# Loading the projection biases inside the projection phase instead of in a block of instructions of their own

## The diff under test

The two loads move from the block of their own to the head of SyncE's part in the projection phase. ScalarE and VectorE wait for both loads there, after the split of the weights and ahead of the first operation that uses a bias. The separate block is gone; tiles, semaphore and all arithmetic stay as they are.

```diff
 def projection_phase(core, tag, q, k, v, v_cols, cols, q_scale, next_raw, qk_bias=None, v_bias=None, v_out=None,
-                     k_cols=D, ahead=None):
+                     k_cols=D, ahead=None, bias_load=None, bias_in=None):
...
             @block.sync
             def _(e):
+                if bias_load is not None:
+                    bias_load(e)
                 e.wait_ge(w_ready, n_split)
                 core.load_raw(e, next_raw)
...
             @block.scalar
             def _(e):
                 act_split()
+                if bias_in is not None:
+                    e.wait_ge(bias_in, 32)
                 n = 0
...
                 dve_split()
                 if ahead is not None:
                     ahead.fill(e)
+                if bias_in is not None:
+                    e.wait_ge(bias_in, 32)
                 n = nv = 0
...
-            bqk, bv = load_biases(core, big, "l1_bqk", "l1_bv")
+            bqk, bv, bias_load, bias_in = bias_tiles(core, big, "l1_bqk", "l1_bv")
             projection_phase(core, "l1p", q, k, v, D, 768, 1.0, [("l1_wo", 512)], qk_bias=bqk, v_bias=bv,
-                             v_out=lambda part, b, kt: v[part][:, b * TPB + kt, :])
+                             v_out=lambda part, b, kt: v[part][:, b * TPB + kt, :], bias_load=bias_load, bias_in=bias_in)
...
-def load_biases(core, big, qk_name, v_name):
+def bias_tiles(core, big, qk_name, v_name):
 
     bqk = big.sb("bqk", [P, 4])
     bv = big.sb("bv", [P, D])
     done = big.sem("bias_in")
-    with core.nc.Block() as block:
-        @block.sync
-        def _(e):
-            e.dma_start(bqk[:], core.arrays[qk_name]).then_inc(done, 16)
-            e.dma_start(bv[:], core.arrays[v_name].partition_broadcast(P)).then_inc(done, 16)
-            e.wait_ge(done, 32)
-    return bqk, bv
+
+    def load(e):
+        e.dma_start(bqk[:], core.arrays[qk_name]).then_inc(done, 16)
+        e.dma_start(bv[:], core.arrays[v_name].partition_broadcast(P)).then_inc(done, 16)
+
+    return bqk, bv, load, done
```

## What the kernel has to compute

```python
def _L1_attn_ref(hidden_states, w_qkv, b_qkv, w_out, b_out):
    qkv = jnp.einsum('bsh,oh->bso', hidden_states, w_qkv) + b_qkv
    q, k, v = jnp.split(qkv, 3, axis=-1)
    scores = jnp.einsum('bqh,bkh->bqk', q, k) / scaling
    probs = jax.nn.softmax(scores, axis=-1)
    context = jnp.einsum('bqk,bkh->bqh', probs, v)
    out = jnp.einsum('bsh,oh->bso', context, w_out) + b_out
    return out
```

## Baseline

| what | value |
| --- | --- |
| median of 3 runs | 1906.2 us (1904.95 to 1908.39) |
| profiled execution | 1907.21 us, span 1906.0 us |
| TensorE busy over the span | 1670.2 us (88%) |
| VectorE, ScalarE, GpSimd busy | 1299.0, 917.1, 459.1 us |
| TensorE idle just before the first matmul of l1p | 10.5 us |
| granted TensorE clock, 560 to 572 us | 1.00 |
| granted TensorE clock, 581.00 to 585.60 us (10 matmuls) | 0.50 |
| granted TensorE clock, 585.60 to 590.00 us (24 matmuls) | 0.97 |

### Profiler output for the unedited kernel

One profiled execution on the slowest core, in us unless ns is written; L12 is line 12 of the kernel. 1 busy time (PEld: TensorE's weight loads), 2 busy tenths in 40 slices (PEclk: granted clock), 3 DMA queues, 4 the chain that ended last, 5 costly groups with the idle time before them and its releaser, 6 DMA issues. The chain is left out here.

```text
span 1906.0 us, 29265 instructions
## 1 busy us (share of the span) xinstructions
PE 1670.2 (88%) x9846; PEld 1080.2 (57%) x9846; DVE 1299.0 (68%) x2445; ACT 917.1 (48%) x2021; POOL 459.1 (24%) x714
## 2 busy tenths in 40 slices
PE   6899999995997889999999379899879958868997
PEld 5344444444886777656666264344458836648886
DVE  4899999957665673566655468899764425655676
ACT  2477878764542342223333246677643346733221
POOL 1210000004140121772222352000041363441001
PEclk9799999997998898999999697999989979985999
DMA  6231111111000009342121234322100049931000
GB/s 204 54 99 40 34 34 42 34 37 50 1 1 9 1 34 356 125 53 79 62 64 46 90 128 103 94 59 59 64 26 1 1 54 93 91 36 65 12 15 20
DMA packets 141374, 117.65 MB, mean 62 GB/s; under 512 B 90458, under 2 KB 111978, under 8 KB 139308
## 3 DMA queue, kind: packets, MB, share of 16 engines
q1 hardware_dynamic: 130284, 94.25, 19.9%
q0 software_dynamic: 10944, 21.54, 4.7%
HBM read 74.44 MB, written 41.29 MB: 61 GB/s over the span
## 5 line engine op out<-in xcount | busy, mean ns | idle before, releaser
L632 DVE TENSOR_REDUCE l_MX_s<-l0a_SM 128x2 f32<-128x1024 f32 x256 | 303.6, 1221 | 20.0 <-PE l0a_SM L621 19.6
L698 ACT ACTIVATE l0a_PT<-l0a_ST 128x512 f32<-128x512 f32 x512 | 271.7, 603 | 91.2 <-PE l0a_ST L690 91.1
L698 ACT ACTIVATE l2a_PT<-l2a_ST 128x512 f32<-128x512 f32 x256 | 137.6, 600 | 64.1 <-PE l2a_ST L690 63.2
L632 DVE TENSOR_REDUCE l2x_MX_s<-l2a_SM 128x2 f32<-128x1024 f32 x128 | 150.7, 1220 | 22.6 <-PE l2a_SM L621 22.5
L690 PE MATMUL l0a_ST<-l_QA_s,l_KA_s 50*128 50x512 f32 x512 | 145.6, 431 | 0.6 <-ACT l0a_PT L698 0.6
L1428 PE MATMUL l1e_UG<-l1e_wall_s,l1e_XTb_s 128*128 x312 | 140.5, 593 | 0.5 <-ACT l1e_XTb_s L1513 0.5
L711 PE MATMUL l0a_PV<-l0a_PT,l_VA_s 128*32 128x512 f32 x1024 | 138.0, 610 | 3.0 <-ACT l0a_PT L698 0.4
L621 PE MATMUL l0a_SM<-l_KA_s,l_QA_s 48*128 48x512 f32 x512 | 135.6, 492 | 5.3 <-DVE l_MX_s L632 4.5
L1521 DVE TENSOR_TENSOR l1e_H_s<-l1e_SU_s,l1e_UG 128x512 f32<-128x512 f32 x55 | 37.8, 687 | 125.1 <-PE l1e_UG L1428 125.1
L690 PEld LDWEIGHTS l0a_ST<-l_QA_s,l_KA_s 50*128 50x128 f32 x512 | 70.1, 189 | 75.6 <-ACT l0a_PT L698 40.2
L621 PEld LDWEIGHTS l0a_SM<-l_KA_s,l_QA_s 48*128 48x128 f32 x512 | 52.9, 191 | 91.7 <-issue 53.9
(11 more groups left out here) (497 smaller groups left out, 4322.5 us busy)
## 6 DMA issues: line engine op xcount, KB each, us to landing
l1e_wall_s<-l_w SPq DMA_DIRECT2D x8, 1536.0 KB, 18.9
l_QA_s<-l_Qs SPq DMA_DIRECT2D x64, 96.0 KB, 2.3
l_KA_s<-l_Ks SPq DMA_DIRECT2D x128, 48.0 KB
l2x_QA_s<-l_Qs SPq DMA_DIRECT2D x192, 32.0 KB, 1.8
l_gathered<-l1e_zero_s SPq DMA_DIRECT2D x1, 4992.0 KB, 17.3
l1e_Xg_s<-l_gathered SPq DMA_DIRECT2D x39, 128.0 KB, 2.1
l_O_s<-l_results SPq DMA_DIRECT2D x16, 256.0 KB, 3.3
l2x_KA_s<-l_Ks SPq DMA_DIRECT2D x64, 64.0 KB, 1.9
```

The lines of the kernel that those rows point to most:

```text
L632: e.tensor_reduce(to, SM[:, number["max", u, i] % 2], AXX, ALU.max).then_inc(mx_done, 1)
L698: e.activation(PT[:, (u * NS + s) % 4, a, :], ST[:, n % 3, :], ACT.Exp).then_inc(exp_done, 1)
```

## Expected

The prediction took a serial hand-over, no busy engine, as the bound where the change acts; 5.5 us off 1906.2 us gave 1900.7 us, with the new waits at no cost and the clock term left out; range 1897.5 to 1903.5 us.

## Timing with the edit

Change in run time: -0.39%.

| | before | after |
| --- | --- | --- |
| median, 7 runs each | 1908.04 us (1904.95 to 1912.22) | 1900.22 us (1897.2 to 1902.6) |
| profiled execution | 1907.21 us, span 1906.0 us | 1899.48 us, span 1898.3 us |
| TensorE busy over the span | 1670.2 us | 1668.9 us |

The ratio of after to before is 0.9961 (95% interval 0.9948 to 0.9975): a gain of 0.25 to 0.52%, or 4.8 to 9.9 us. With the runs added since the prediction, the kernel before stands at 1908.04 us, where 1906.2 us had been known.

What follows compares the result with a forecast made beforehand.

Steps and rivals of the forecast that it cites:

- What leaves the chain: Between feed-forward and projection phase: the landing of the biases, 3.2 us after issue, leaves the chain ahead of ScalarE's weight split.
- a serial hand-over from GpSimd over SyncE to ScalarE: Feed-forward to projection: GpSimd ends at 572.15 us, SyncE issues the second bias load at 574.47, ScalarE splits at 578.13.
- The size of the gain: Weight split and TensorE's start in the projection phase come 5.5 us earlier and the gain stays to the end: 1900.7 us.
- another boundary of the same program: Third block's feed-forward to fourth block's attention, without such a block: ScalarE's split starts 0.48 us after GpSimd's end.
- The alternative that ScalarE starts only when SyncE does: At the start of the projection phase: ScalarE starts at about 574.1 us, gain 4.0 us, time 1902.2 us.
- The term for TensorE's clock: TensorE's first ten projection matmuls, at half clock after 10.5 us idle: up to 2 us more if they no longer are.
- The slack of the new waits: Projection phase: biases land at about 577.7 us, first use at 578.6 us, so the new waits should cost nothing.
- The way to a slower kernel: Later stages: two or three begin at 1.2 instead of 2.4 GHz, lose 2 to 3 us each; time about 1908 us.

## Looking back

### Why the prediction was right

**The cause.** The kernel is faster because the block of its own held every engine behind SyncE. Measured from the end of GpSimd's last operation of the feed-forward phase (the zero of the times below), ScalarE's weight split started 5.98 us later before the change and 0.48 us later after it: 5.50 us, and TensorE's first matmul moved by 5.51 us. Runs with parts of the block put back split this. An empty block costs 1.70 us (ScalarE at 2.18 us), since all engines join SyncE, which first clears the ended phase's 18 semaphores. Clearing 18 more in the kernel before moved SyncE's first load by 1.03 us; by that, an estimate, about 1.0 of the 1.70 us are the clears, and what makes up the rest is open. Issuing the two loads in the block adds 1.07 us (3.25 us), and waiting there for them to land adds 2.73 us (5.98 us). 1.70 + 1.07 + 2.73 = 5.50 us. This split rests on one trace of each kernel; the measured times are too wide apart to show it (a gain of 0.2 to 4.2 us with the block kept but its wait removed).

**What leaves the chain: named in part.** The prediction saw a serial hand-over from GpSimd over SyncE to ScalarE, and gave the landing of the biases as what the change takes out of it. Waiting for the landing was 2.73 us of the 5.50 us; the other 2.77 us were joining SyncE and issuing the two loads in the block. The sum came out all the same, because the 5.5 us were not added up from parts but taken from a boundary that has none of them.

**The size of the gain: right.** The prediction read 5.5 us from another boundary of the same program, without such a block, where ScalarE followed GpSimd's end by 0.48 us, and forecast 1900.7 us. The measured median is 1900.22 us, and the gain, by the ratio of 0.9961 (0.9948 to 0.9975), is 4.8 to 9.9 us; a second measurement gave 0.9965 (0.9949 to 0.9981). That 1900.7 us lies within 0.5 us of the median is in part luck: the median of the kernel before rose from 1906.2 to 1908.04 us with more runs, and the medians differ by 7.8 us and not by 5.5 us. The alternative that ScalarE starts only when SyncE does, for a gain of 4.0 us, didn't happen: ScalarE starts 1.46 us ahead of SyncE's first load. The Trainium skill, "Trainium Architecture — The Big Picture", section "Inside one NeuronCore", says that each engine has an instruction stream of its own and that they meet only through semaphores; the trace agrees, with ScalarE at 0.48 us and SyncE's first load at 1.94 us behind the same event. In the kernel before, it was the end of the extra block that made them meet.

**The term for TensorE's clock: neither all nor nothing.** The prediction allowed up to 2 us more if TensorE's first matmuls no longer ran at half clock, and put nothing of it into the sum. The stretch was still there after 5.0 us of idle time, but the first matmul at full clock came 3.55 us after TensorE's start instead of 4.80 us. By the time the next batch's first tile is taken out, the gain is 6.1 us (22.46 against 16.36 us), so in this pair of traces the term measured 0.6 us. That gives 0.32% in all, inside the interval of either measurement. The size is not firm: from TensorE's start to that tile it took 12.80 to 12.84 us in the three traces without a separate block and 13.06 to 13.56 us in the four with one, 0.2 to 0.8 us more. That the shorter idle time brings the gain is not shown, since with the clears doubled in the kernel before TensorE idled longest, 11.5 us, and reached full clock after 3.97 us.

**The slack of the new waits: right in its verdict, wrong in a number.** The prediction had the biases landing 0.9 us ahead of their first use, with 3.2 us from issue to landing. With the loads issued inside the projection phase the landing took 3.9 us, and 0.3 us was left. That it cost nothing didn't hang on this slack: with SyncE's clears doubled in the kernel after the change the biases came about 1 us late, ScalarE's first tile waited for them, and the next batch's first tile was still taken out 16.35 us after the zero, because TensorE has four tiles of PSUM, the memory that it writes its products to, to fill before it needs one back.

**The way to a slower kernel: not seen.** The prediction feared that later stages would shift against TensorE's clock, lose 2 to 3 us each and eat the gain. From the second block's output phase to the end one and the same kernel took 1218.0 us in one trace and 1224.9 us in another, and the kernel before took 1221.2 us, between them. So of the 7.7 us between the span of the kernel before and that of the first trace after the change 5.5 us are shown to belong to the change, 0.6 us are the clock in the same phase, and the rest is not shown to belong to it.

### What to carry to other kernels

In this kernel a block of instructions in which one engine alone does something small costs all engines a meeting with that engine and with whatever it does between blocks: here 1.7 us when empty, 2.8 us with two loads issued in it, and 5.5 us with the wait for their landing. Put such loads at the head of the phase that uses them and the wait ahead of the first use; first look whether a buffer downstream (here four PSUM tiles) absorbs a late landing. To price a boundary, look for one of the same kind in the same trace; here it gave ScalarE's start to 0.01 us, while the time of whole executions spreads by some microseconds.

### What was not expected of the hardware

- Clearing semaphores has a price: 18 more clears on SyncE moved its first load from 1.94 to 2.97 us after GpSimd's end, 57 ns each. In the kernel before, where ScalarE must meet SyncE, its split moved from 5.98 to 6.96 us; in the kernel after it stayed at 0.48 us.
- The same 128 KB broadcast load landed after 3.2 us where the 256 KB weight load was issued 2.7 us or more behind it (the kernel before and the three others with a separate block) and after 3.9 to 4.1 us where that load was issued 0.5 to 1.2 us behind it (the three traces without a block). That the weight load is the reason is not shown. The smaller bias of 2 KB took 1.6 to 1.8 us. The Trainium skill, "DMA: Bandwidth & Descriptors", section "Anatomy of one DMA — SWDGE (gpsimd) path", has a fit for transfers of the gpsimd path of 2.0 us plus the bytes over 436 GB/s; an estimate by it is 2.3 us for 128 KB. This case's load goes by another path, as SyncE issues it, and took 3.2 to 4.1 us; no run here shows the fit on its own path.
- TensorE's clock fell between 1.3 and 2.3 us after its last matmul: the window 572 to 573 us of the kernel before has a granted clock of 0.62 and the one behind it 0.50, the last matmul having ended at 570.66 us. Shortening the idle time from 10.5 to 5.0 us did not avoid the fall. Nor does the clock's term go by idle time alone: from TensorE's start to the next batch's first tile it took 13.43 us after 10.5 us of idle time, 13.06 us after 11.5, 13.08 us after 7.8, 13.56 us after 6.7, and 12.80 to 12.84 us after 5.0 us. The differences are those of the stretch at half clock: in the same order the first matmul at full clock came 4.80, 3.97, 3.99, 5.16 and 3.48 to 3.55 us after TensorE's start, and half of a difference there is within 0.1 us what the tile came later. What sets the length of the stretch is left open.
